# One semaphore for the transposes and one for the products of an expert unit on TensorE

## The chip, the cores and the metric

The kernel runs on one core of a Trainium2 chip. The metric is the device time of one execution in microseconds (us); lower is better. The engines are TensorE (PE in the profile, its weight loads PEld), VectorE (DVE), ScalarE (ACT), GpSimd (POOL) and SyncE (SP). Each has its own instruction queue, worked through in order; between engines only semaphores order the work: an instruction adds to one when it is done, and another engine waits until its count has reached a number.

## What is computed

The reference, cut to what matters (32 sequences of 128 tokens of width 128):

```python
x = x + xattn(layernorm(x), ctx, W_qkv, W_out, b_out)        # 16 heads of 64
def moe(x, Wg, bg, Wgu, bgu, Wd, bd):                        # 16 experts, best 2 per token
    logits = x @ Wg.T + bg
    top_vals, top_idx = top_k(logits, 2); cw = softmax(top_vals) placed at top_idx
    gu = einsum('th,ehf->tef', x, Wgu) + bgu
    gate, up = minimum(gu[..., ::2], 7), clip(gu[..., 1::2], -7, 7)
    gated = (up + 1) * gate * sigmoid(1.702 * gate)
    return einsum('teh,te->th', einsum('tef,efh->teh', gated, Wd) + bd, cw)
x = x + moe(layernorm(x), Wg, bg, Wgu, bgu, Wd, bd)
```

## The kernel before, in words

The first 450 us are attention and routing. Sixteen pairs of sequences are worked through in eight steps `(p, r)` each. The routing gives every token two places in an HBM buffer `places` that is sorted by expert; GpSimd scatters the normalized rows there (`scatter`, L814). Products take operands as a float16 high and a float16 low part, so that three matmuls stand for one product (`three`, L1384 to L1386); `plus_bias` (L1591) puts a matmul for the bias ahead.

**The expert units.** The sorted rows are taken as 40 blocks, 0 to 39. Blocks 0 to 17 have two tiles of 128 rows, each with its expert; from 18 on every third, and the last, has one tile that two experts share. Unit q on TensorE (`expert_steps` at L1617) does four things, each for another block: it turns (transposes) the rows of block q (L1624, counted by `t_mm`), multiplies block q-1 with the gate/up weights (L1591 and L1384 to L1386 on `bias_gu`, `ctx_sb`; `gu_mm`), turns the inner rows `hidden` of block q-3 (L1640, `ht_mm`) and multiplies block q-4 with the down weights (`bias_d`, `w_d`; `d_mm`). Ahead of the gate/up products of every third unit (q-1 divisible by 3) TensorE's queue reads six expert numbers from SBUF (`load_experts`, L1608).

Around it, for unit q:

- ScalarE: `outputs` takes the down products of block q-5 out with the routing weight (`z`, L663), `expert_steps` copies the turned rows of block q (`bT`, L671), the high part of the turned inner rows of block q-3 (`hT`, L677), and makes the sigmoid of block q-1 (`sig`, L682).
- VectorE: glu (L1349) and `hidden` (L1352) of block q-2, gate and up (both L1360) of block q-1, then the low part of the turned inner rows of block q-3 (`hT`, L1365).
- GpSimd: `send` scatters `z` of block q-5 into `results` (L928), one indirect DMA for each tile. Before it, it waits for `t_mm` and `gu_mm` of unit q.
- SyncE loads the rows of the blocks, twelve blocks ahead at most.

**Order.** Nothing is scheduled at run time; the order of each queue is that of the loops. In `over_last` units 0 to 12 stand beside the last attention steps (16,1) to (17,5); TensorE does unit q before step (p, r), ScalarE, VectorE and GpSimd do the step first (ScalarE's `outputs` before it). Units 13 to 15 stand beside the three parts of `table`, in which VectorE makes the table of the blocks from 18 on. After that there are only units, up to 44. Beside the steps GpSimd also scatters the last rows into `places` (`last_rows`, L859 to L865), paced by `t_mm` and `gu_mm`.

TensorE waits ahead of an inner turn of block v for `h_ok` (hidden of v) and `ht_lo`. Up to v = 8 all inner turns use one PSUM bank, and `ht_lo` must have reached v: the low part of block v-1 has been taken out. After that there are two banks and v-1 will do.

At the end `results` is read back, added to x and sent out.

Of the kernel before, what the change touches and what calls it, by code (L numbers as in the profile page):

```python
# [26 lines left out]
ALU = mybir.AluOpType  # L27
# [3 lines left out]
P = 128  # L31
# [9 lines left out]
def xattn_moe_kernel(nc, x, ctx, W_qkv, W_out, b_out, Wg, bg, Wgu, bgu, Wd, bd, out):  # L41
# [32 lines left out]
    with es:  # L74
# [126 lines left out]
        table_cols table_mm table_ok cleared  # L201
        t_mm t_ok gu_mm gate_ok up_ok sig_ok glu_ok h_ok ht_mm ht_hi ht_lo d_mm z_ok
        sum_ok fin_ok fin_sent""".split()
# [81 lines left out]
        def block_live(q, lag):  # L285
            return 0 <= q - lag < BPAIRS
# [222 lines left out]
        def _(act):  # L509
# [147 lines left out]
            def outputs(q, u, i):  # L657
                if block_live(q, 5):
                    wait(act, "d_mm", q - 4)
                    wait_sent(act, q - 5 - NZ)  # L660
                    n = tiles(q - 5)
                    for t in range(n):
                        nc.scalar.activation(z[:, (q - 5) % NZ, t, :], d_bank(q - 5)[:, t * P:(t + 1) * P], ACT.Copy,  # L663
                                             scale=rows_in[:, (q - 5) % NBUF, t, P:P + 1]).then_inc(s["z_ok"], 2 // n)

            def expert_steps(q, u, i):
                if block_live(q, 0):
                    wait(act, "t_mm", q + 1)
                    wait(act, "gu_mm", q - 1)
                    n = tiles(q)  # L670
                    nc.scalar.activation(bT[:, u % 2, 0:n].rearrange("p a b c -> p (a b c)"), t_bank(q)[:, 0:n * 256],  # L671
                                         ACT.Copy).then_inc(s["t_ok"], 1)
                if block_live(q, 3):
                    wait(act, "ht_mm", q - 2)
                    wait(act, "d_mm", q - 4)
                    n = tiles(q - 3) * P
                    nc.scalar.activation(hT[:, (u + 1) % 2, HI, 0:n], ht_bank(q - 3)[:, 0:n], ACT.Copy).then_inc(s["ht_hi"], 1)  # L677
# [14 lines left out]
        def _(pool):  # L692
# [164 lines left out]
            def last_rows(p, r):  # L857

                unit = (p - PAIRS) * STEPS + r - 1  # L859
                for k, (q, row, c) in enumerate(LAST_ROWS.get((p, r), ())):  # L860
                    if k == 0:
                        wait(pool, "t_mm", unit + 1)
                    else:
                        wait(pool, "gu_mm", unit)
                    scatter(q, (row,), (c,))  # L865
# [53 lines left out]
            def send(q, u, i):  # L919
                if block_live(q, 5):  # L920
                    for t in range(tiles(q - 5)):
                        wait(pool, "z_ok", q * 2 - 9 + t if tiles(q - 5) == 2 else q * 2 - 8)
                        if t == 0:
                            wait(pool, "t_mm", min(q + 1, BPAIRS))
                        else:
                            wait(pool, "gu_mm", min(q, BPAIRS))
                        to = rows_in[:, (q - 5) % NBUF, t, P + 1:ROW].bitcast(U32)
# [9 lines left out]
        def _(dve):  # L937
# [406 lines left out]
            def expert_steps(q, u, i):  # L1344
                if block_live(q, 2):
# [4 lines left out]
                    wait(dve, "glu_ok", q - 1)  # L1350
                    wait(dve, "ht_mm", q - 3)
                    nc.vector.scalar_tensor_tensor(out=hidden[:, u % 2, 0:n], in0=up[:, u % 2, 0:n], scalar=1.0 - LIMIT,  # L1352
                                                   in1=glu[:, 0:n, :], op0=ALU.max, op1=ALU.mult).then_inc(s["h_ok"], 1)
                if block_live(q, 1):
                    wait(dve, "gu_mm", q)
                    wait(dve, "h_ok", q - 2)
                    b, n = (u + 1) % 2, tiles(q - 1)
                    bank = gu_bank(q - 1)[:, :].rearrange("p (t c f) -> p t c f", t=2, c=2)
                    for c, (to, most, done) in enumerate(((gate, LIMIT, "gate_ok"), (up, 1.0 + LIMIT, "up_ok"))):
                        nc.vector.tensor_scalar(to[:, b, 0:n], bank[:, 0:n, c, :], scale_from[:, 5:6], most,  # L1360
                                                ALU.mult, ALU.min).then_inc(s[done], 1)
                if block_live(q, 3):
                    wait(dve, "ht_hi", q - 2)
                    n = tiles(q - 3) * P
                    nc.vector.tensor_tensor(hT[:, (u + 1) % 2, LO, 0:n], ht_bank(q - 3)[:, 0:n], hT[:, (u + 1) % 2, HI, 0:n],  # L1365
                                            ALU.subtract).then_inc(s["ht_lo"], 1)

# [13 lines left out]
        def _(pe):  # L1381
# [234 lines left out]

            def expert_steps(q, u, i):  # L1617
                if block_live(q, 0):
                    pe.wait_ge(block_in[u], i * 32 + 32)
                    wait(pe, "t_ok", q if q <= FIRST else q - 1)  # L1620
                    for t in range(tiles(q)):
                        for h in range(2):
                            at = (2 * t + h) * P
                            last = nc.tensor.transpose(t_bank(q)[:, at:at + P], rows16[:, u, t, h * P:(h + 1) * P], ident16[:, :])  # L1624
                    last.then_inc(s["t_mm"], 1)
                if block_live(q, 1):
# [4 lines left out]
                    for t, rows, e in portions(q - 1):  # L1631
                        last = plus_bias(gu_bank(q - 1)[0:rows, t * 256:(t + 1) * 256], bT[:, b, t, HI, 0:rows], bT[:, b, t, LO, 0:rows],
                                         w_gu[:, HI, e, :], w_gu[:, LO, e, :], bias_gu[:, e, :])
                    last.then_inc(s["gu_mm"], 1)
                if block_live(q, 3):
                    v = q - 3
                    wait(pe, "h_ok", v + 1)
                    wait(pe, "ht_lo", v if v <= TWO else v - 1)
                    for t in range(tiles(v)):
                        last = nc.tensor.transpose(ht_bank(v)[:, t * P:(t + 1) * P], hidden[:, v % 2, t, :], ident[:, :])  # L1640
                    last.then_inc(s["ht_mm"], 1)
                if block_live(q, 4):
# [3 lines left out]
                    for t, rows, e in portions(v):  # L1646
                        at = slice(t * P, t * P + rows)
                        last = plus_bias(d_bank(v)[0:rows, t * P:(t + 1) * P], hT[:, v % 2, HI, at], hT[:, v % 2, LO, at],
                                         w_d[:, HI, e, :], w_d[:, LO, e, :], bias_d[:, e, :])
                    last.then_inc(s["d_mm"], 1)  # L1650

# [26 lines left out]
```

## Time and profile before

| | us |
|---|---|
| median of 3 runs | 595.93 (595.03 to 596.62) |
| the profiled execution, its own time | 595.45 |
| its span, first to last instruction | 593.7 |
| busy in the span: PE / PEld | 520.4 (88%) / 444.5 (75%) |
| busy: DVE / ACT / POOL | 521.4 (88%) / 482.3 (81%) / 464.8 (78%) |
| mean granted TensorE clock | 0.971 of full speed |

The profiled execution lasts 595.45 us, of which 593.7 are its span; 1.75 us lie outside. Times below are counted from the span's start. A busy share is an average over stages with different limits, so each stage has to be read for itself. Ends of matmuls are modelled; their starts are the surer number.

### The profile page before, as it was taken

The page shows a single profiled execution, that of the slowest core. Times are in us where ns is not written, and L with a number is a line of the kernel's source. Part 1 is how long each engine was busy: PE and PEld are TensorE (multiplying, and loading weights), DVE is VectorE, ACT ScalarE, POOL GpSimd, SP SyncE. Part 2 cuts the span into 40 slices and gives each one's busy share as a digit, 9 for nine tenths or more (in the row PEclk, how much of TensorE's full clock was granted, in tenths as well). Part 3 has the DMA queues.
Part 4 walks back from the last instruction along what each step waited for, and adds up shares of the span by engine and source line. Part 5 has one row for each costly group of instructions (what it writes and reads, how often), then busy time and mean ns, then how long its engine had stood idle before and what let it go on. Part 6 is the DMA issues. An engine that isn't in the chain of part 4 may idle for free.

```text
span 593.7 us, 20076 instructions
## 1 busy us (share of the span) xinstructions
PE 520.4 (88%) x6712; PEld 444.5 (75%) x6712; DVE 521.4 (88%) x1496; ACT 482.3 (81%) x1364; POOL 464.8 (78%) x567
## 2 busy tenths in 40 slices
PE   1898999999999999999999999999867778999800
PEld 0567889898999998989898899998755556666500
DVE  4779999999999999999999999999997879877606
ACT  0898999999999999999999999999966565766500
POOL 8986766789898988989898898988884577777730
PEclk9899999999999999999999999999999998999955
DMA  9793166129306384930762393075603232333149
GB/s 267 198 328 66 17 197 195 42 54 328 89 12 181 85 270 132 321 87 12 221 198 45 71 322 87 19 236 177 121 20 86 67 95 74 104 91 96 48 125 317
DMA packets 69704, 81.64 MB, mean 138 GB/s; under 512 B 8117, under 2 KB 47565, under 8 KB 69605
## 3 DMA queue, kind: packets, MB, share of 16 engines
q1 hardware_dynamic: 56244, 67.60, 39.8%
q0 software_dynamic: 4352, 8.47, 4.3%
q10 hardware_dynamic: 9008, 4.30, 2.7%
q8 instruction: 57, 0.93, 0.7%
q14 instruction: 43, 0.34, 0.2%
HBM read 18.82 MB, written 46.31 MB: 110 GB/s over the span
## 4 chain that ended last, share of the span: by engine, by line
PE 69%; DVE 14%; ACT 6%; issue 6%; DMA 3%; ACTq 2%; POOL 0%; POOLq 0%; SPq 0%; DVEq 0%
PE bank L1385 16%; PE bank L1384 16%; PE bank L1386 16%; PE bank L1502 8%; PE bank L1550 5%; PE bank L1591 3%; DMA ctx_sb<-results 2%; ACT probs L612 1%; ACTq L511 1%; DVE pT L1251 1%; DVE qmax L1230 1%; PE bank L1640 1%; PE bank L1394 1%; PE bank L1624 1%; PE bank L1529 1%
## 5 line engine op out<-in xcount | busy, mean ns | idle before, releaser
L612 ACT ACTIVATE probs<-bank,nbias 128x128 f32<-128x128 f32 x512 | 146.4, 369 | 4.2
L1251 DVE TENSOR_TENSOR pT<-bank,pT 128x512 f16<-128x512 f32 x128 | 87.2, 681 | 9.4 <-ACT pT L631 6.9
L928 POOL DMA_INDIRECT results<-z,stage x72 | 71.6, 995 | 21.8 <-issue 14.0
L1230 DVE TENSOR_REDUCE qmax<-bank 128x4 f32<-128x512 f32 x128 | 86.8, 678 | 0.6 <-PE bank L1386 0.6
L1384 PE MATMUL bank<-keys,q_pad 128*128 128x128 f16 x480 | 86.6, 219 | 0.0
L1386 PE MATMUL bank<-keys,q_pad 128*128 128x128 f16 x480 | 86.6, 219 | 0.0
L1385 PE MATMUL bank<-keys,q_pad 128*128 128x128 f16 x480 | 86.6, 219 | 0.0
L814 POOL DMA_INDIRECT places<-payload,slots x64 | 66.0, 1032 | 22.4 <-issue 8.7
L1502 PE MATMUL bank<-ident,probs 128*128 128x128 f32 x512 | 78.3, 275 | 4.5 <-DVE pT L1251 4.0
L631 ACT ACTIVATE pT<-bank 128x512 f16<-128x512 f32 x128 | 78.2, 611 | 4.2 <-PE bank L1502 3.4
L1384 PE MATMUL bank<-xT,w_qkv 128*128 128x256 f16 x256 | 70.0, 274 | 0.4 <-DVE q_nat L1259 0.3
L1385 PE MATMUL bank<-xT,w_qkv 128*128 128x256 f16 x256 | 69.9, 273 | 0.0
L1386 PE MATMUL bank<-xT,w_qkv 128*128 128x256 f16 x256 | 69.9, 273 | 0.0
L773 POOL TENSOR_TENSOR keys<-qkf,zeros 128x512 f16<-128x512 f32 x45 | 57.5, 1277 | 9.3 <-ACT qkf L557 8.5
L1385 PE MATMUL bank<-v,pT 128*128 128x65 f16 x512 | 59.6, 193 | 0.0
L1384 PE MATMUL bank<-v,pT 128*128 128x65 f16 x512 | 59.5, 192 | 0.1
L1386 PE MATMUL bank<-v,pT 128*128 128x65 f16 x512 | 59.3, 193 | 0.0
L1502 PEld LDWEIGHTS bank<-ident,probs 128*128 128x128 f32 x512 | 53.9, 141 | 7.0 <-issue 6.1
L1550 PE MATMUL bank<-ident,o_nat 128*128 128x128 f32 x256 | 53.0, 289 | 5.0 <-DVE oT L1227 4.8
L776 POOL TENSOR_TENSOR keys<-qkf,keys 128x512 f16<-128x512 f32 x45 | 53.9, 1198 | 3.5
L1384 PEld LDWEIGHTS bank<-v,pT 128*128 128x128 f16 x512 | 48.8, 99 | 7.8 <-issue 0.3
L1286 DVE TENSOR_TENSOR o_nat<-bank,rsum 128x256 f32<-128x256 f32 x128 | 52.5, 410 | 0.8
(266 smaller groups left out, 1953.4 us busy)
## 6 DMA issues: line engine op xcount, KB each, us to landing
places<-z SPq DMA_DIRECT2D x8, 4160.0 KB, 14.8
q_pad<-q_nat SPq DMA_DIRECT2D x120, 128.0 KB, 2.4
stage<-places SPq DMA_DIRECT2D x64, 65.0 KB, 1.9
ctx_sb<-results SPq DMA_DIRECT2D x14, 256.0 KB, 4.7
ctx_sb<-in_ctx_dram ACTq DMA_DIRECT2D x4, 512.0 KB, 10.6
stage<-in_L_ffn_Wgu_dram SPq DMA_DIRECT2D x1, 2048.0 KB, 9.6
out_dram<-x_sb ACTq DMA_DIRECT2D x7, 256.0 KB, 5.4
stage<-in_L_xattn_W_qkv_dram SPq DMA_DIRECT2D x3, 512.0 KB, 6.7
```

Of the source, the lines that this page charges most:

```text
L612: last = nc.scalar.activation(probs[:, b, k, :], score_bank[b][:, k * P:(k + 1) * P], ACT.Exp, bias=nbias[:, b, k:k + 1], scale=exp_scale)
L631: nc.scalar.activation(pT[:, r % 2, HI, :], pt_bank[:, :], ACT.Copy).then_inc(s["pt_hi"], 1)
L773: nc.gpsimd.tensor_tensor(qk_item(par, t, HI), each, zeros[:, :].rearrange("p (i n) -> p i n", i=2), ALU.add).then_inc(s["qk_high"], 1)
L814: nc.gpsimd.indirect_dma_start(out=places, out_offset=bass.IndirectOffsetOnAxis(ap=slots[:, q % 2, 2 * j + c:2 * j + c + 1], axis=0), in_= ...
L928: nc.gpsimd.indirect_dma_start(out=results, out_offset=bass.IndirectOffsetOnAxis(ap=to, axis=0), in_=z[:, (q - 5) % NZ, t, :], in_offset=None,
L1230: nc.vector.tensor_reduce(qmax[:, r % 2, :], score_bank[r % 2][:, :].rearrange("p (h k) -> p h k", h=4), AX.X, ALU.max).then_inc(s["qmax_o ...
L1251: nc.vector.tensor_tensor(pT[:, r % 2, LO, :], pt_bank[:, :], pT[:, r % 2, HI, :], ALU.subtract).then_inc(s["pt_lo"], 1)
L1384: nc.tensor.matmul(dst, a_hi, b_hi, start=start, stop=False)
L1385: nc.tensor.matmul(dst, a_hi, b_lo, start=False, stop=False)
L1386: return nc.tensor.matmul(dst, a_lo, b_hi, start=False, stop=stop)
L1502: last = nc.tensor.transpose(pt_bank[:, k * P:(k + 1) * P], probs[:, r % 2, k, :], ident[:, :])
L1550: last = nc.tensor.transpose(ot_bank[:, at:at + P], o_nat[:, (r - 5) % 4, k * P:(k + 1) * P], ident[:, :])
```

## The change

TensorE's four counts of a unit become two: `turned`, added to after both turns, and `multiplied`, after both products. For that the inner turn of block q-3 moves ahead of the gate/up products. Every wait for one of the four old counts becomes a wait for the new one in which that work is contained. VectorE's low part (L1365) moves ahead of gate and up.

```diff
-        t_mm t_ok gu_mm gate_ok up_ok sig_ok glu_ok h_ok ht_mm ht_hi ht_lo d_mm z_ok
+        turned t_ok multiplied gate_ok up_ok sig_ok glu_ok h_ok ht_hi ht_lo z_ok
...
             def outputs(q, u, i):
                 if block_live(q, 5):
-                    wait(act, "d_mm", q - 4)
+                    wait(act, "multiplied", q - 1)
...
             def expert_steps(q, u, i):
                 if block_live(q, 0):
-                    wait(act, "t_mm", q + 1)
-                    wait(act, "gu_mm", q - 1)
+                    wait(act, "turned", q + 1)
+                    wait(act, "multiplied", q - 1)
...
                 if block_live(q, 3):
-                    wait(act, "ht_mm", q - 2)
-                    wait(act, "d_mm", q - 4)
+                    wait(act, "turned", q + 1)
+                    wait(act, "multiplied", q - 1)
...
                     if k == 0:
-                        wait(pool, "t_mm", unit + 1)
+                        wait(pool, "turned", unit + 1)
                     else:
-                        wait(pool, "gu_mm", unit)
+                        wait(pool, "multiplied", unit)
                     scatter(q, (row,), (c,))
...
                         if t == 0:
-                            wait(pool, "t_mm", min(q + 1, BPAIRS))
+                            wait(pool, "turned", min(q + 1, BPAIRS))
                         else:
-                            wait(pool, "gu_mm", min(q, BPAIRS))
+                            wait(pool, "multiplied", min(q, BPAIRS))
...
                     wait(dve, "glu_ok", q - 1)
-                    wait(dve, "ht_mm", q - 3)
+                    wait(dve, "turned", q)
...
+                if block_live(q, 3):
+                    wait(dve, "ht_hi", q - 2)
+                    n = tiles(q - 3) * P
+                    nc.vector.tensor_tensor(hT[:, (u + 1) % 2, LO, 0:n], ht_bank(q - 3)[:, 0:n], hT[:, (u + 1) % 2, HI, 0:n],
+                                            ALU.subtract).then_inc(s["ht_lo"], 1)
                 if block_live(q, 1):
-                    wait(dve, "gu_mm", q)
+                    wait(dve, "multiplied", q)
...
-                if block_live(q, 3):
-                    wait(dve, "ht_hi", q - 2)
...
             def expert_steps(q, u, i):
+                last = None
                 if block_live(q, 0):
...
-                    last.then_inc(s["t_mm"], 1)
+                if block_live(q, 3):
+                    v = q - 3
+                    wait(pe, "h_ok", v + 1)
+                    wait(pe, "ht_lo", v if v <= TWO else v - 1)
+                    for t in range(tiles(v)):
+                        last = nc.tensor.transpose(ht_bank(v)[:, t * P:(t + 1) * P], hidden[:, v % 2, t, :], ident[:, :])
+                if last is not None:
+                    last.then_inc(s["turned"], 1)
+                last = None
                 if block_live(q, 1):
                     load_experts(q - 1)
...
-                    last.then_inc(s["gu_mm"], 1)
-                if block_live(q, 3):
-                    v = q - 3
-                    wait(pe, "h_ok", v + 1)
-                    wait(pe, "ht_lo", v if v <= TWO else v - 1)
...
-                    last.then_inc(s["ht_mm"], 1)
                 if block_live(q, 4):
...
-                    last.then_inc(s["d_mm"], 1)
+                if last is not None:
+                    last.then_inc(s["multiplied"], 1)
```

## Rows read from the trace of the kernel before

**Rows 1.** By stretch: length, busy us (instructions) of PE, PEld, DVE, ACT, POOL; clock; DMA.
```profile
470.00:500.00 30.00, 23.38 (x224) 17.42 (x221) 23.89 (x95) 16.68 (x50) 23.25 (x24) 0.94 0.28 80
500.00:560.00 60.00, 54.79 (x514) 38.72 (x515) 46.24 (x130) 39.64 (x117) 45.78 (x47) 1.00 0.32 88
```
**Rows 2.** Timeline of POOL, 440 to 594: start, us, engine, line, work, [idle before, releaser].
```profile
466.30 0.31 POOL L712 TENSOR_SCALAR var_eps<-mv 128x2 f32<-128x2 f32 x1 [1.11 <-DVE mv L1282]
...
470.19 1.13 POOL L928 DMA_INDIRECT results<-z,stage  x1 [0.31 <-DVE payload L1326]
...
491.54 0.96 POOL L814 DMA_INDIRECT places<-payload,slots  x1 [0.30 <-issue]
...
563.93 0.97 POOL L928 DMA_INDIRECT results<-z,stage  x1 [0.31 <-issue]
...
570.31 0.97 POOL L928 DMA_INDIRECT results<-z,stage  x1 [0.30 <-issue]
```
**Rows 3.** The chain that ended last, 564 to 594: start, us, what.
```profile
570.31 2.07 DMA results<-z,stage
```
**Rows 4.** Timeline of PE in unit 28: gate/up products, then the inner turn.
```profile
530.68 0.28 PE L1385 MATMUL bank<-ctx_sb,bT 128*128 x1
530.80 0.27 PE L1386 MATMUL bank<-ctx_sb,bT 128*128 x1
530.91 0.27 PE L1640 MATMUL bank<-ident,hidden 128*128 128x128 f32 x1
```
**Rows 5.** Timeline of PE: the rows' turns that open units 29 and 32.
```profile
531.79 0.27 PE L1624 MATMUL bank<-ident,stage 128*128 128x128 f16 x2
...
539.01 0.27 PE L1624 MATMUL bank<-ident,stage 128*128 128x128 f16 x2
```
**Rows 6.** Timeline of PE: starts of gate/up products in units 4, 7 and 8.
```profile
461.81 0.28 PE L1591 MATMUL bank<-bias_gu,ones 128*128 x1
...
470.83 0.28 PE L1591 MATMUL bank<-bias_gu,ones 128*128 x1 [0.71 <-issue]
...
474.81 0.38 PE L1624 MATMUL bank<-ident,stage 128*128 128x128 f16 x4 [1.05 <-ACT bT L671]
475.14 0.28 PE L1591 MATMUL bank<-bias_gu,ones 128*128 x1
```
**Rows 7.** Timeline of ACT, back to back around unit 5.
```profile
464.65 0.42 ACT L682 ACTIVATE sig<-gate 128x256 f32<-128x256 f32 x1 [0.83 <-DVE gate L1360]
464.97 0.61 ACT L663 ACTIVATE z<-bank,stage 128x128 f32<-128x128 f32 x2
465.48 0.60 ACT L671 ACTIVATE bT<-bank 128x512 f16<-128x512 f16 x1
465.95 0.39 ACT L677 ACTIVATE hT<-bank 128x256 f16<-128x256 f32 x1
```
**Rows 8.** Timeline of DVE in the same stretch: step (16,6), then unit 5.
```profile
464.14 0.48 DVE L1360 TENSOR_SCALAR gate<-bank,scale_from 128x256 f32<-128x256 f32 x1
...
464.93 0.41 DVE L1365 TENSOR_TENSOR hT<-bank,hT 128x256 f16<-128x256 f32 x1
465.26 0.34 DVE L1238 SCALAR_TENSOR_TENSOR x_sb<-bank,fac,x_sb 128x128 f32<-128x128 f32 x1
...
465.91 0.30 DVE L1282 BATCH_NORM_AGGREGATE mv<-stats 128x2 f32<-128x6 f32 x2
466.12 0.41 DVE L1349 TENSOR_TENSOR glu<-gate,sig 128x256 f32<-128x256 f32 x1
466.57 0.42 DVE L1352 SCALAR_TENSOR_TENSOR hidden<-up,glu 128x256 f32<-128x256 f32 x1
```
**Rows 9.** Timeline of DVE later: the last rows' slots, and the table's end.
```profile
488.55 0.21 DVE L1314 TENSOR_REDUCE slots<-picked 128x4 uint32<-128x64 f32 x1
...
496.41 0.21 DVE L1208 TENSOR_SCALAR table_f<-picks 128x1 f32<-128x1 f32 x1
```
**Rows 10.** Timeline of ACT at the end: `z` of block 36.
```profile
560.62 0.62 ACT L663 ACTIVATE z<-bank,stage 128x128 f32<-128x128 f32 x2
```

More of the change, by code:

```diff
@@ L1361, in expert_steps @@
                                                 ALU.mult, ALU.min).then_inc(s[done], 1)
-                if block_live(q, 3):
-                    wait(dve, "ht_hi", q - 2)
-                    n = tiles(q - 3) * P
-                    nc.vector.tensor_tensor(hT[:, (u + 1) % 2, LO, 0:n], ht_bank(q - 3)[:, 0:n], hT[:, (u + 1) % 2, HI, 0:n],
-                                            ALU.subtract).then_inc(s["ht_lo"], 1)
             over_last(nothing, step, expert_steps, table)
@@ L1633, in expert_steps @@
                                          w_gu[:, HI, e, :], w_gu[:, LO, e, :], bias_gu[:, e, :])
-                    last.then_inc(s["gu_mm"], 1)
-                if block_live(q, 3):
-                    v = q - 3
-                    wait(pe, "h_ok", v + 1)
-                    wait(pe, "ht_lo", v if v <= TWO else v - 1)
-                    for t in range(tiles(v)):
-                        last = nc.tensor.transpose(ht_bank(v)[:, t * P:(t + 1) * P], hidden[:, v % 2, t, :], ident[:, :])
-                    last.then_inc(s["ht_mm"], 1)
                 if block_live(q, 4):
```

## The prediction

> **What bounds the kernel now.** I read the stretches first, then the queue that ends last, then the expert units. From 470 us GpSimd is full: in the 60 us from 500 it holds 47 scatters [rows 1], one each 1.28 us, and the gap ahead of each is 0.30 us whoever is named as releaser. So from the first scatter of results at 470.19 to the last at 570.31 [rows 2] its queue runs at its own pace, through results and last rows alike; then the last landing, the reading back and the sending out follow [rows 3]. TensorE is nearly full too, but its work is not what the end hangs on: `z` of block 36 is ready at 560.98 (0.36 us after 560.62, the first of two) [rows 10] and its scatter starts at 563.93 [rows 2], which with the gap of 0.30 leaves 2.65 us. Block 36 is the tightest of the late blocks; those from 12 to 29 have five or more. So the time changes in two ways only: GpSimd's stream starts later or is halted, or the units fall so far behind that its stock of finished blocks runs out.
>
> **The counts themselves.** Of 160 updates 86 are left. I price them at nothing: the last gate/up matmul, which carries one, is followed by the inner turn after 0.11 us, and the matmul before it, which carries none, by 0.12 us [rows 4]. The Trainium skill's page "TensorE: Matmul & The Clock Gate", "The cost: per-tile semaphore tail", says that increments on completion serialize at 26.3 ns each; by it 74 fewer would be an estimated 1.9 us of TensorE's time. The row shows no such tail where an update stands between two matmuls.
>
> **The inner turn moves ahead of the gate/up products.** Its two matmuls cost the same in both places. But it waits for `hidden` of block q-3 and, through block 8, for the low part of the block before, and what waits behind it now is the gate/up products and the reading of the expert numbers. Where that reading is exposed it costs: unit 7, which reads, has 0.71 us of idle TensorE ahead of its gate/up products; unit 8, which doesn't, starts them 0.33 us after its rows' turn, back to back [rows 6]. So some 0.7 us, and the other turn's 0.25 us no longer stands between.
>
> **Gate and up wait for the down products.** Before, gate could start when the gate/up products were done; in unit 28 that is 0.88 us before the next unit opens (530.91 to 531.79 [rows 4, 5]). Now gate starts at the unit's end, the sigmoid 0.51 us after gate, and `z`, behind the sigmoid in ScalarE's queue, 0.32 after that [rows 7, 8]. `z`, which started as soon as its down products were done, so starts 0.83 us later against them. **Low part ahead of gate:** 0.33 us later gate where both are ready (464.93 to 465.26 [rows 8]); it also makes gate wait for what the low part waits for. VectorE's queue holds gate, up and the next glu and `hidden` behind these waits, and ScalarE's sigmoid, `z` and `bT` wait for gate.
>
> **Replay of the units beside the last steps.** I put the old durations into the new order, each start being the latest of its waits. A semaphore takes 0.03 us from VectorE to ScalarE (gate ends 464.62, its sigmoid starts 464.65 [rows 7, 8]); to TensorE I estimate 0.14.
>
> - *Unit 4.* VectorE takes the low part of block 0 right behind `hidden` of block 1 now, and ends it near 462.3; the inner turn of block 1 starts 462.4, then the reading and 0.25 us of the turn: gate/up products start 463.4 instead of 461.81 [rows 6]. The turn that stood behind them is already done, so the unit ends 1.2 us late, 465.35. Gate of block 3, held for that end, starts 465.4 instead of 464.14. Step (16,6) follows it: the statistics `mv` end 467.1 instead of 466.2 [rows 8], and GpSimd's work on them, which nothing else holds, starts 467.2 instead of 466.30 [rows 2]. **GpSimd: +0.9.**
> - *Units 5 and 6* stay 1.2 late. *Unit 7:* the low part of block 3 ends 472.5, the reading is behind it, gate/up products 473.6 instead of 470.83; with the turn's share back, the unit ends 2.0 late.
> - *Unit 8:* ScalarE's high part of block 4 stands behind the copy of the router's `yT`, which TensorE makes only after unit 7; so the low part of block 4 ends 477.45, gate and sigmoid follow it, and `z` of block 3, which the down products wait for, ends 478.8: 2.7 late. *Unit 9:* 2.9. *Unit 10*, with a reading: 3.2. *Unit 11*, whose down products wait for `z` of block 6: 3.7.
> - *Last rows.* Their slots come from VectorE behind unit 11: 492.2 instead of 488.55 [rows 9], done 492.4, scatter not before 492.7. GpSimd by its own delay would be there at 491.54 + 0.9 = 492.4 [rows 2]. The scatter after that waits for unit 12's down products, 493.9, so 494.2, where the queue alone would have it at 493.7 (492.4 + 1.28). **GpSimd: +0.9 becomes +1.5.** The sends before it have 0.7 us or more left.
> - *Units 12 to 15.* VectorE's table ends 4.2 us late (496.41 becomes 500.6 [rows 9]), TensorE waits for it, and unit 16 opens 4.2 late.
>
> **After unit 16.** TensorE took 7.22 us for three units (531.79 to 539.01 [rows 5]), 2.41 each. The new order closes a loop over two engines: gate, 0.51 later sigmoid, 0.32 `z`, 0.51 `bT`, 0.47 high part, 0.43 to the low part, 0.33 next gate [rows 7, 8]: 2.57 us for blocks of two tiles. With one block of three at half the size I estimate 2.57 + 2.13 + 2.08, 2.26 on average, under TensorE's 2.41. While the loop fills, the units lose a little more, 4.2 to 5 us; I take 4.5. `hidden` ends 1.84 us after gate (0.51 and 0.42 for the sigmoid, 0.04, 0.45 from glu to `hidden`, 0.42 [rows 7, 8]) and is needed one unit and 0.3 us later, so the turn mostly finds it ready. Nothing gives the delay back.
>
> **Sum.** At block 36 `z` is late by 4.5 and by 0.83 for the sigmoid ahead of it: 5.33. The cover is 2.65 and GpSimd's own delay 1.5: 4.15. The scatters lose the other 1.2. In all 1.5 + 1.2 = 2.7 us on the profiled execution's 595.45: 598.15. The median of the runs shown, 595.93, lies 0.48 higher, so I forecast 598.6. Ends: a delay of 3 gives no second loss, +1.5; one of 6.5 gives 7.33 - 4.15 + 1.5 = 4.7. The granted clock fell to half for a few us once between 470 and 500 (mean 0.94 [rows 1]), after TensorE had waited; the replay adds waits, and a second fall would cost up to 1 us more. No moved step issues a DMA. SyncE's loads run up to twelve blocks ahead, and a few us on GpSimd leave them early.
>
> **Rivals.**
> *The cover holds.* If the units lose less than 3.3 us (4.15 - 0.83), GpSimd never starves and only the start of its stream counts: +0.2 to +1.5, 596.1 to 597.4, not slower. The mechanism is the reading: if TensorE's queue passes the waiting inner turn and reads the numbers meanwhile, units 4, 7 and 10 keep 0.7 each and the delay is 4.5 - 2.1 = 2.4. For it speaks that in the later units the idle time ahead of these products is shorter; against it unit 7, which shows 0.71 of it exposed [rows 6]. The Trainium skill, "Perfetto Trace Analysis" (the life of a TensorE instruction), says that a TensorE instruction goes into a wait queue and the sequencer is then free for the next one. No row here shows whether the wait for the low part is such a one or holds the sequencer itself.
> *A slower rhythm.* If the loop and TensorE's unit don't interleave, each of the 24 units from 16 on takes 0.1 to 0.2 more: the delay is 7 to 9, the loss 5 to 7.5, 601 to 603.5.
> *No loss or a gain.* Updates that do cost something shorten the units, but GpSimd's pace stays, and it decides as long as the units aren't later than now. Its stream can start earlier only by its idle time ahead of 466.30, 1.11 us [rows 2]: 594.8 at best. If the change does nothing, 595.9.
>
> **Numbers.** Forecast 0.58 (597.5 to 600.6), cover 0.27, slower rhythm 0.10, no loss or gain 0.05. A measurement of this kernel tells 0.3% from no change, 1.8 us: slower is above 597.7, faster below 594.1. Slower: 0.57 + 0.10 = 0.67; same: 0.27, 0.01 and 0.02, 0.30; faster 0.03. The range leaves out the lower third of the cover's case and the gain, and the upper half of the slow rhythm: 596.3 to 602.0.
>
> **What would show it.** In the changed profile: the first scatter of results 0.5 to 1.3 us later; gate/up products of units 4, 7 and 10 with 0.7 us of waiting; the table's end some 4 us later; and for the first time gaps over 0.30 ahead of the late scatters. If these gaps are absent, the cover held. If TensorE's three units take 7.2 us late in the stage, the rhythm is right; if 7.5 or more, the third case. I am wrong from the ground up if GpSimd's stream starts at the old time and the table ends less than 2 us late.

## The result and the profile after

The changed kernel takes 601.98 us (median of 7 runs, 600.88 to 602.51), the kernel before 595.93 (8 runs beside them): ratio 1.0099, 95% interval 1.0082 to 1.0116. The forecast was 598.6 in 596.3 to 602.0. Sign and place were right, the loss of 6.05 us is more than twice the 2.7 forecast. The profiled execution took 601.61 us (span 599.9).

Executions start the expert units up to 1 us earlier or later than one another. So where I compare units or scatters of two kernels, the delay is taken against unit 2's opening (455.66 before, 455.75 after), and is worked out from the starts in the two timelines.

GpSimd's timeline after, as in [rows 2]: start, us, engine, line, work, idle ahead of it and releaser.
```profile
467.24 0.31 POOL L712 TENSOR_SCALAR var_eps<-mv 128x2 f32<-128x2 f32 x1 [1.40 <-DVE mv L1282]
...
471.12 1.00 POOL L928 DMA_INDIRECT results<-z,stage  x1 [0.30 <-PE bank L1386]
...
486.60 0.98 POOL L928 DMA_INDIRECT results<-z,stage  x1 [1.00 <-PE bank L1386]
...
495.19 0.96 POOL L814 DMA_INDIRECT places<-payload,slots  x1 [1.62 <-DVE slots L1314]
...
546.30 0.98 POOL L928 DMA_INDIRECT results<-z,stage  x1 [0.58 <-issue]
...
555.88 0.97 POOL L928 DMA_INDIRECT results<-z,stage  x1 [0.84 <-ACT z L663]
...
563.16 0.97 POOL L928 DMA_INDIRECT results<-z,stage  x1 [1.05 <-ACT z L663]
...
569.93 0.97 POOL L928 DMA_INDIRECT results<-z,stage  x1 [0.49 <-ACT z L663]
...
576.31 0.97 POOL L928 DMA_INDIRECT results<-z,stage  x1 [0.30 <-issue]
```
The stream starts 0.9 us later, as forecast, and its last scatter 6.0 us later. In between it now waits, which it never did before behind the first scatter (no gap over 0.31 us): four times for 0.5 to 1.0 us between 484 and 493 (one is shown), 1.62 us for the slots of the last rows, and four times from 546 on for blocks that are not ready. What follows the last scatter is the old tail: 23.39 us from 570.31 to the end of the span before, 23.59 after.

TensorE in unit 7, against [rows 6]: the rows' turn, the inner turn, the gate/up products, the first down product, the router's turn, then unit 8's rows.
```profile
471.01 0.38 PE L1625 MATMUL bank<-ident,stage 128*128 128x128 f16 x4 [0.27 <-ACT bT L671]
472.86 0.48 PE L1631 MATMUL bank<-ident,hidden 128*128 128x128 f32 x2 [1.46 <-DVE hT L1357]
473.81 0.39 PE L1591 MATMUL bank<-bias_gu,ones 128*128 x1 [0.47 <-DVE up L1365]
473.99 0.42 PE L1384 MATMUL bank<-ctx_sb,bT 128*128 x1
474.21 0.42 PE L1385 MATMUL bank<-ctx_sb,bT 128*128 x1
...
475.49 0.31 PE L1591 MATMUL bank<-bias_d,ones 128*128 x1
...
476.34 0.45 PE L1525 MATMUL bank<-ident,y 128*128 128x128 f32 x2
477.85 0.38 PE L1625 MATMUL bank<-ident,stage 128*128 128x128 f16 x4 [1.05 <-ACT bT L671]
```
Before, the products of this unit started at 470.83 and filled the time in which `hidden` and the low part were made. Now TensorE waits 1.46 us for the low part, then 0.95 us pass to the first product (0.33 in unit 8, which reads no expert numbers), and the products stand 0.21 us apart instead of 0.12 [rows 4]. VectorE at that time: the end of a step's work for the router, `hidden` of block 4, the low part of block 3, then `up`.
```profile
470.83 0.75 DVE L1326 TENSOR_TENSOR payload<-y,payload 128x256 f16<-128x256 f32 x2
471.50 0.41 DVE L1349 TENSOR_TENSOR glu<-gate,sig 128x256 f32<-128x256 f32 x1
471.95 0.43 DVE L1352 SCALAR_TENSOR_TENSOR hidden<-up,glu 128x256 f32<-128x256 f32 x1
472.29 0.42 DVE L1357 TENSOR_TENSOR hT<-bank,hT 128x256 f16<-128x256 f32 x1
...
473.02 0.48 DVE L1365 TENSOR_SCALAR up<-bank,scale_from 128x256 f32<-128x256 f32 x1
```
The inner turn of block 4 needs this `hidden`, which ends at 472.38, only 0.33 us before the low part; in units 4 and 9 the two ends also lie 0.35 and 0.34 us apart. So the one bank up to block 8, which makes the turn wait for the low part too, explains a third of a microsecond in each; the rest of the wait is VectorE coming late.

The stretches after, as in [rows 1] (length, busy us and instructions of PE, PEld, DVE, ACT, POOL, then granted clock, DMA share, GB/s):
```profile
460.00:473.00 13.00, 9.53 (x96) 6.82 (x94) 10.85 (x34) 6.57 (x19) 6.22 (x10) 1.00 0.29 72
473.00:476.50 3.50, 3.03 (x19) 2.22 (x19) 1.34 (x4) 0.93 (x3) 2.58 (x4) 0.51 0.24 59
476.50:483.00 6.50, 3.81 (x35) 2.52 (x33) 2.81 (x9) 2.84 (x8) 5.02 (x5) 1.00 0.32 83
483.00:486.80 3.80, 3.80 (x27) 2.98 (x26) 3.10 (x15) 2.17 (x7) 2.24 (x3) 0.55 0.33 94
486.80:500.00 13.20, 9.77 (x93) 6.51 (x90) 9.78 (x38) 7.03 (x23) 8.85 (x10) 1.00 0.24 69
500.00:560.00 60.00, 53.97 (x510) 36.51 (x509) 48.75 (x143) 36.55 (x115) 45.17 (x47) 1.00 0.32 88
```
The clock falls to 1.2 GHz twice, with units 7 and 9 in it (the kernel before: once, granted 0.50 in 491.0 to 494.4, with unit 13 in it).

`z` of block 36 at the end, against [rows 10]:
```profile
568.81 0.61 ACT L663 ACTIVATE z<-bank,stage 128x128 f32<-128x128 f32 x2
```
It starts 8.19 us later than before; the scatter of it, the one at 569.93 above, 6.0 us later than 563.93 [rows 2].

### The profile page after: what moved, and what is told of

The parts are those of the page before. It is cut to its first block, busy times and chain, and to the rows that moved or that the text cites. A ratio compares the mean times of both kernels' runs of the same rounds, so it can differ in the third digit from the quotient of the medians.

```text
span 599.9 us, 20080 instructions
## 1 busy us (share of the span) xinstructions
PE 526.1 (88%) x6712; PEld 445.4 (74%) x6712; DVE 524.9 (88%) x1496; ACT 479.1 (80%) x1364; POOL 465.3 (78%) x567
## 4 chain that ended last, share of the span: by engine, by line
PE 69%; DVE 14%; issue 6%; ACT 6%; DMA 4%; SPq 0%; POOL 0%; POOLq 0%; ACTq 0%; DVEq 0%
PE bank L1385 16%; PE bank L1384 16%; PE bank L1386 16%; PE bank L1502 8%; PE bank L1550 5%; PE bank L1591 3%; DMA ctx_sb<-results 2%; DMA x_sb<-in_x_dram 2%; ACT probs L612 1%; DVE pT L1251 1%; DVE part_largest L960 1%; PE bank L1631 1%; DVE qmax L1230 1%; PE bank L1394 1%; DVE gate L1365 1%
## 5 line engine op out<-in xcount | busy, mean ns | idle before, releaser
L682 ACT ACTIVATE sig<-gate 128x256 f32<-128x256 f32 (+1 forms) x40 | 15.8, 395 | 48.5 <-DVE gate L1365 48.5
```

## Experiments

The delays of all kernels in one table, in us against unit 2's opening and the kernel before; each is read from one execution, and the ratio from all. "Three" is the mean of three units from 18 to 39 (7.185 before). The ratio is to the kernel before, with its 95% interval.

| kernel | unit 8 | unit 16 | unit 39 | z of 36 | last scatter | three | ratio |
|---|---|---|---|---|---|---|---|
| changed | 2.94 | 6.43 | 7.54 | 8.10 | 5.91 | 7.263 | 1.0099 (1.0082 to 1.0116) |
| e1 inner turn ahead | 3.96 | 7.43 | 8.25 | 8.29 | 6.12 | 7.193 | 1.0129 (1.0111 to 1.0147) |
| e2 low part ahead | 1.06 | 4.33 | 4.83 | 5.63 | 3.43 | 7.197 | 1.0065 (1.0047 to 1.0083) |
| e3 products' counts as one | 0.00 | 1.04 | 2.35 | 2.91 | 0.72 | 7.362 | 1.0016 (1.0003 to 1.0028) |
| e4 e1 and e2 | 2.78 | 5.48 | 6.50 | 6.54 | 4.36 | 7.165 | 1.0099 (1.0074 to 1.0124) |
| e5 reading first | 2.22 | 5.33 | 6.14 | 6.68 | 4.49 | 7.240 | 1.0085 (1.0053 to 1.0117) |
| e6 kept busy | 2.14 | 4.90 | 6.85 | 7.43 | 5.23 | 7.264 | 1.0071 (1.0049 to 1.0093) |
| e7 e1 from unit 16 on | 0.00 | -0.01 | 0.78 | 0.73 | 0.57 | 7.200 | 1.0002 (0.9991 to 1.0013) |
| e8 reading first, before | 0.06 | 0.76 | 0.12 | 0.09 | 0.44 | 7.190 | 1.0000 (0.9987 to 1.0012) |
| e9 e5 and e6 | 1.34 | 4.28 | 5.14 | 5.68 | 3.50 | 7.247 | 1.0047 (1.0030 to 1.0063) |
| e10 scatter ahead, before | 0.01 | -0.02 | -0.06 | -0.09 | -0.42 | 7.187 | 0.9981 (0.9967 to 0.9995) |
| e11 more updates, before | 0.00 | 0.02 | 0.02 | 0.01 | 0.43 | 7.185 | 1.0008 (0.9998 to 1.0019) |
| e12 scatter ahead, changed | 2.49 | 6.22 | 7.74 | 8.29 | 6.09 | 7.213 | 1.0099 (1.0079 to 1.0118) |

In e7, e8 and e11 GpSimd's stream of results starts as before (to 0.01 us) and never waits, and still its last scatter comes 0.4 to 0.6 us later: such differences in that column say nothing where GpSimd does not wait. In e8 the reading stands ahead of the turn that opens a unit, so its unit 16 only seems late.

**Which part of the change costs it: e1 to e4.**

e1: the inner turn alone moves.
```diff
                     last.then_inc(s["t_mm"], 1)
+                if block_live(q, 3):
+                    v = q - 3
...
+                    last.then_inc(s["ht_mm"], 1)
                 if block_live(q, 1):
                     load_experts(q - 1)
...
-                    last.then_inc(s["ht_mm"], 1)
                 if block_live(q, 4):
```


> The kernel before with one edit: TensorE's inner turn stands ahead of its gate/up products; four counts, VectorE's order as before. In the changed kernel unit 18 opens 7.1 us later and the run is 6.1 us longer. Theory A (the order costs it: gate/up products stand behind the inner turn, which until block 8 waits for the low part of the block before): unit 18 opens 4 to 6 us late here, and the time is 598 to 601. Theory B (the shared count costs it: gate waits for the down products): gate still follows the gate/up products, so unit 18 opens at most 2 us late and the time is 595.5 to 597.

Measured 602.77 us, above the expected 598 to 601, with unit 18 8.19 us late instead of 4 to 6: the order alone costs all of the loss, and a little more. In its unit 7 TensorE waits even longer for the inner turn, since the low part of block 3 is made behind gate and up:
```profile
471.80 0.38 PE L1624 MATMUL bank<-ident,stage 128*128 128x128 f16 x4
473.88 0.41 PE L1631 MATMUL bank<-ident,hidden 128*128 128x128 f32 x2 [1.70 <-DVE hT L1365]
474.83 0.28 PE L1591 MATMUL bank<-bias_gu,ones 128*128 x1 [0.55 <-issue]
```

e2: VectorE's low part alone moves.
```diff
+                if block_live(q, 3):
+                    wait(dve, "ht_hi", q - 2)
...
                 if block_live(q, 1):
                     wait(dve, "gu_mm", q)
...
-                if block_live(q, 3):
-                    wait(dve, "ht_hi", q - 2)
```


> The kernel before with one edit: VectorE takes the low part of an inner turn ahead of gate and up; TensorE's order and its four counts as before. Gate now waits for the inner turn, which stands behind the gate/up products, and for ScalarE's high part of it: about 1.3 us later gate in every unit. Theory B (a late gate is what costs): this alone delays unit 18 by 3 us or more and the time is 597.5 to 600. Theory A: only the 0.33 us of the low part matter, unit 18 less than 1.5 us late, 595.5 to 596.8.

Measured 598.94, unit 18 4.74 us late: what was expected by theory B. A gate that waits for the inner turn behind its own unit's products costs too; but this wait isn't in the changed kernel, where the turn comes first.

e3: the two counts of the products become one, and every wait for either becomes a wait for it; the order stays.
```diff
-                    wait(dve, "gu_mm", q)
+                    wait(dve, "multiplied", q)
...
-                    last.then_inc(s["gu_mm"], 1)
+                    if not block_live(q, 4):
+                        last.then_inc(s["multiplied"], 1)
...
-                    last.then_inc(s["d_mm"], 1)
+                    last.then_inc(s["multiplied"], 1)
```


> The kernel before with one edit: gate/up and down products have one count, raised at the unit's last down product; the inner turn stays between them with a count of its own, VectorE's order as before. Gate so waits for the inner turn and the down products. Theory B: unit 18 opens 4 to 7 us late, and the time is 598.5 to 602, near the changed kernel's 602.0. Theory A: unit 18 at most 2 us late, 595.5 to 597.5.

Measured 596.48. Gate behind the down products costs next to nothing up to unit 10 and 0.18 us in three units later on (7.362 against 7.185); nearly all of it goes into GpSimd's cover. In the form that the changed kernel has, theory B falls as the main cause; alone, this count costs 0.16% (0.03 to 0.28).

e4: both moves, four counts.
```diff
+                if block_live(q, 3):
+                    wait(dve, "ht_hi", q - 2)
...
                 if block_live(q, 1):
                     wait(dve, "gu_mm", q)
...
                     last.then_inc(s["t_mm"], 1)
+                if block_live(q, 3):
+                    v = q - 3
...
                 if block_live(q, 1):
                     load_experts(q - 1)
```


> The changed kernel's order of TensorE (rows, inner turn, gate/up, down) and of VectorE (low part ahead of gate), but with the four counts of the kernel before: gate waits for the gate/up products alone, bT for the rows alone, z and the high part for their own. Theory A (order): near the changed kernel, unit 18 opens 5 to 7 us late, 600 to 602. Theory B (shared counts): unit 18 at most 3 us late, 596 to 598.5. If the loss comes from TensorE's clock, which in the changed kernel is 0.50 in 473.0 to 476.3 and 483.1 to 486.7, the stretches at 0.50 will differ with the time: each costs 0.7 to 0.8 us where products stand in it.

Measured 600.66, the changed kernel's ratio within both intervals: the order makes the loss with four counts as with two. With the inner turn ahead, the low part ahead of gate helps (unit 39 at 6.50 instead of 8.25). The clock fell here too, to 0.53 in 472.0 to 475.6 and 0.50 in 482.4 to 485.6, and once more, 0.66 over 505 to 510. What the shared counts add to this order stays open. In the traces the changed kernel's last scatter comes 1.55 us later than here, and e12, with the same order and counts as the changed kernel, agrees with it to 0.2 us. But the trace here is of the shortest of four executions (599.25 to 602.04 us), and the ratios are equal to within some 0.3%. About 0.5 us of the 1.55 are the sigmoid ahead of `z`, shown below; the count `turned` was not tried alone.

**Where the order costs it: e7.**
```diff
+                if block_live(q, 3) and q >= 16:
...
                 if block_live(q, 1):
                     load_experts(q - 1)
...
-                if block_live(q, 3):
+                if block_live(q, 3) and q < 16:
```


> The kernel before with four counts, where the inner turn stands ahead of the gate/up products only from unit 16 on, and behind them up to unit 15. Theory of the first units (the inner turn has to wait only while the last steps of the other stages share the engines): unit 16 opens as before, no delay arises later, 595.3 to 597. Theory of every unit: three units take 7.3 us or more from unit 18 on instead of 7.22, and the time is 598 to 602.

Measured 596.25. From unit 16 on the new order costs 0.7 us once, in units 16 and 17, and 0.1 after that; three units take 7.20. So most of the loss arises in units 4 to 15, where the last steps of the other stages share VectorE and ScalarE with the units and the inner turn has something to wait for.

**The reading: e5 and e8.**

e5, on the changed kernel:
```diff
+                if block_live(q, 1):
+                    load_experts(q - 1)
                 if block_live(q, 3):
                     v = q - 3
                     wait(pe, "h_ok", v + 1)
```


> The changed kernel with one edit: TensorE reads the expert numbers between the rows' turn and the inner turn, so that the reading runs while the inner turn waits. In the changed kernel the gate/up products start 1.03, 0.95 and 0.42 us after the inner turn of units 4, 7 and 10, which read, and 0.33 us after it in unit 8, which does not. If the exposed reading is what the forecast took too small: those three starts come 0.3 us after the inner turn, unit 18 opens 1.4 us or more earlier than the changed kernel's 512.3 and the time is 599.5 to 600.7. If it is not: unit 18 within 0.5 us of it, 601 to 602.5.

In units 4 and 7 the starts are as expected, 0.30 and 0.33 us behind the inner turn; in unit 10 it is 0.45, no better than before. Unit 18 opens 1.24 us earlier against unit 2, less than the 1.4 expected. Unit 7:
```profile
472.82 0.54 PE L1633 MATMUL bank<-ident,hidden 128*128 128x128 f32 x2 [1.47 <-DVE hT L1357]
473.15 0.42 PE L1591 MATMUL bank<-bias_gu,ones 128*128 x1
```
The view of the changed kernel names VectorE's `up` as what released the products of unit 7 (473.81); here they start at 473.15, before that `up` ends (473.45), so it was the reading that held them. The time, 601.69 (599.57 to 602.45), missed what was expected and tells nothing by itself: the profiled execution's last scatter is 1.42 us earlier than the changed kernel's, but what follows it took 25.24 us instead of 23.59. The reading is a real term, of 1.1 us at unit 16, and it was in the forecast.

e8, on the kernel before:
```diff
+                if block_live(q, 1) and (q - 1) // 3 not in (0, FIRST // 3):
+                    load_experts(q - 1)
                 if block_live(q, 0):
                     pe.wait_ge(block_in[u], i * 32 + 32)
```


> The kernel before with one edit: TensorE reads the expert numbers ahead of the rows' turn of the unit that needs them (not for the first and the seventh group). The 0.71 us of idle time ahead of the gate/up products of unit 7 should go, and with it as much in units 10 and 13. If GpSimd's stream sets the end, the units only come earlier and the time stays: 595.0 to 596.3, and the first scatter of results starts at most 0.4 us earlier. If the units set it: 593.5 to 594.5.

Measured 596.33, ratio 1.0000 (0.9987 to 1.0012). Products of unit 7 start 0.54 us earlier, unit 8 opens 0.06 later: in the old order this idle time costs nothing, since the inner turn waits for the low part of block 3 either way (0.35 us before, 0.75 here).

**The clock: e6 and e9.**

e6, on the changed kernel (the bank is written anew by the products that follow, so nothing of the result changes):
```diff
             def expert_steps(q, u, i):
                 last = None
+                if q in {8: 7}:
+                    wait(pe, "up_ok", q - 2)
+                    for _ in range({8: 7}[q]):
+                        nc.tensor.matmul(gu_bank(q - 1)[:, 0:256], ident16[:, :], w_gu[:, HI, 0, :], start=True, stop=True)
...
+                if q in {7: 10, 9: 9}:
+                    wait(pe, "up_ok", q - 2)
+                    for _ in range({7: 10, 9: 9}[q]):
+                        nc.tensor.matmul(gu_bank(q - 1)[:, 0:256], ident16[:, :], w_gu[:, HI, 0, :], start=True, stop=True)
                 if block_live(q, 3):
                     v = q - 3
                     wait(pe, "h_ok", v + 1)
```


> The changed kernel with dummy products added where TensorE waits: 10 in unit 7 and 9 in unit 9 between the rows' turn and the inner turn, and 7 ahead of the rows of unit 8, each 0.12 us at the full clock, into the bank that the next gate/up products overwrite. Clock theory: the granted clock, 0.50 in 473.0 to 476.3 and 483.1 to 486.7 of the changed kernel, stays at 1.00 from 460 to 490; units 7 and 9 each win back 0.7 us, unit 18 opens 1.2 to 1.7 us earlier, and the time is 599.8 to 600.8. Waiting theory (the products wait for VectorE and ScalarE whatever the clock): the clock may stay up, but unit 18 opens within 0.6 us of the changed kernel and the time is 601.3 to 602.8.

Measured 600.80. The clock stays up where it fell, and falls once later, where no dummy stands:
```profile
473.00:476.50 3.50, 2.96 (x27) 2.04 (x25) 1.22 (x3) 1.54 (x5) 2.59 (x4) 1.00 0.26 62
...
483.00:486.80 3.80, 3.05 (x28) 1.83 (x26) 3.29 (x11) 2.88 (x11) 2.88 (x4) 1.00 0.38 98
...
506.00:510.00 4.00, 3.47 (x24) 2.85 (x23) 2.60 (x7) 1.75 (x6) 3.09 (x4) 0.57 0.41 110
```
Unit 16 opens 4.90 us late instead of 6.43: the two stretches cost 1.5 us. The stretch at 506 takes about half of that back: between units 16 and 18 the delay grows by 1.39 us here, by 0.56 in the changed kernel. So unit 18 (6.29) opens only 0.70 us earlier, which lies between the two expectations (1.2 to 1.7, and at most 0.6).

e9 has both edits and further dummies (the cut is against e6):
```diff
-                if q in {7: 10, 9: 9}:
+                if q in {7: 10, 9: 9, 12: 8, 14: 5, 16: 7}:
...
+                if block_live(q, 1):
+                    load_experts(q - 1)
```


> The changed kernel with both earlier edits: the expert numbers read ahead of the inner turn, and dummy products where TensorE waits (units 7, 8 and 9 as before, and 8, 5 and 7 of them ahead of the inner turns of units 12, 14 and 16). Against the second unit, unit 18 opens 7.0 us late in the changed kernel, 5.7 with the reading moved, and about 5.3 with the clock held up to 506. If the two terms add up: 4.2 to 4.8 us late here, no stretch at 0.50 from 460 to 560, and 598.2 to 599.7. If they don't (each hides the other): 5.2 us or more, 599.8 to 601.5.

Measured 598.66, unit 18 at 4.70, both as expected if the terms add up. At unit 16 the reading alone gave 1.10 us and the clock alone 1.53; together they give 2.15, so they add up but for 0.5 us. The clock is at 1.00 throughout:
```profile
460.00:500.00 40.00, 34.26 (x315) 23.40 (x313) 30.16 (x108) 20.92 (x63) 26.31 (x31) 1.00 0.29 77
500.00:560.00 60.00, 56.31 (x524) 38.07 (x524) 48.35 (x135) 36.27 (x114) 44.88 (x46) 1.00 0.32 88
```
and the scatter of block 36 stands to its `z` as in the changed kernel (ScalarE, then GpSimd):
```profile
566.08 0.61 ACT L663 ACTIVATE z<-bank,stage 128x128 f32<-128x128 f32 x2
...
567.20 0.97 POOL L928 DMA_INDIRECT results<-z,stage  x1 [0.70 <-ACT z L663]
```

**What sets the end: e10 and e12.** Both have the same edit, on the kernel before and on the changed one:
```diff
-                if p == PAIRS and r < 6:
+                if p == PAIRS and r <= 6:
                     last_rows(p, r)
...
-                if p > PAIRS or p == PAIRS and r >= 6:
+                if p > PAIRS or p == PAIRS and r >= 7:
                     last_rows(p, r)
```


> The kernel before with one edit on GpSimd alone: the scatter of a last row in step (16,6), at 468.81 in the profile, is queued ahead of that step's statistics (466.30) instead of behind them, into idle time. If GpSimd's stream sets the end: its first scatter of results starts 0.8 to 1.2 us earlier, the units keep their times, the last scatter is 0.6 to 1.2 us earlier, and the time is 594.8 to 595.5, ratio 0.998 to 0.999. If the units set the end: the last scatter stays and the ratio is 1.000 within 0.0005.

Measured 595.03, ratio 0.9981, as expected if GpSimd's stream sets the end. GpSimd's timeline of e10: the scatter fills the idle time ahead of the statistics.
```profile
464.62 0.97 POOL L814 DMA_INDIRECT places<-payload,slots  x1 [0.30 <-issue]
465.67 0.22 POOL L712 TENSOR_SCALAR var_eps<-mv 128x2 f32<-128x2 f32 x1
...
467.85 1.07 POOL L928 DMA_INDIRECT results<-z,stage  x1 [0.63 <-ACT z L663]
...
569.02 0.97 POOL L928 DMA_INDIRECT results<-z,stage  x1 [0.30 <-issue]
```
The first scatter of results is 1.46 us earlier against unit 2, the last only 0.42, less than expected; no gap behind the first is over 0.31, so the rest went into longer scatters: 1.008 us in the mean of all 78 behind the first against 0.994 before. In e7, e8 and e11, whose streams start as before, the mean is 1.000 to 1.002, so the kernel before was profiled in an execution with short scatters; against those three the last scatter of e10 is 0.85 to 1.0 us earlier. Why scatters differ from one execution to another stays open.

> The changed kernel with the same edit on GpSimd as was tried on the kernel before: the scatter of step (16,6) queued ahead of that step's statistics, so that the stream of results starts about 1 us earlier. In the kernel before, where GpSimd never waits after that, it moves the end. If in the changed kernel the late units set the end (GpSimd waits 1.62 us for the slots of the last rows at 495.19 and 0.5 to 1.0 us four times from 546 on): the gain is used up in those waits, the scatter of the last rows stays at 495.0 to 495.4, the last scatter within 0.3 us of 576.3, and the time is 601.3 to 602.6. If its own stream still sets it: the last scatter 0.6 to 1.4 us earlier and 600.4 to 601.2.

Measured 601.84, ratio 1.0099: nothing gained, as the theory of the late units has it. In the changed kernel the waits use the gain up:
```profile
494.13 0.96 POOL L814 DMA_INDIRECT places<-payload,slots  x1 [1.63 <-DVE slots L1314]
...
562.43 0.97 POOL L928 DMA_INDIRECT results<-z,stage  x1 [1.02 <-ACT z L663]
...
575.54 0.97 POOL L928 DMA_INDIRECT results<-z,stage  x1 [0.30 <-issue]
```
Against unit 2's opening the first and the last of these are 0.1 us earlier and 0.2 us later than the changed kernel's 495.19 and 576.31.

**The updates: e11.**
```diff
-                nc.tensor.matmul(dst, ones16[:, 0:a_hi.shape[-1]], bias, start=True, stop=False)
-                return three(dst, a_hi, a_lo, b_hi, b_lo, start=False)
+                nc.tensor.matmul(dst, ones16[:, 0:a_hi.shape[-1]], bias, start=True, stop=False).then_inc(s["spare"], 1)
+                nc.tensor.matmul(dst, a_hi, b_hi, start=False, stop=False).then_inc(s["spare"], 1)
+                nc.tensor.matmul(dst, a_hi, b_lo, start=False, stop=False).then_inc(s["spare"], 1)
+                return nc.tensor.matmul(dst, a_lo, b_hi, start=False, stop=True)
```


> The kernel before with 480 further updates of a count that nobody waits for: on three of the four matmuls of each gate/up and down product, twelve in a unit. By the spacing read from the profile (0.11 us behind a matmul with an update, 0.12 behind one without) they cost nothing: unit 18 opens as before, 595.5 to 596.5. By the Trainium skill's 26.3 ns for each (TensorE: Matmul & The Clock Gate, The cost: per-tile semaphore tail) an estimated 0.3 us a unit more, three units from unit 18 on take 8.1 us instead of 7.2, the late units are 8 to 12 us later, and the time is 600 to 606.

Measured 596.87, ratio 1.0008 (0.9998 to 1.0019). Every unit from 4 to 39 but one opens within 0.02 us of the kernel before, three units take 7.185 us in both. Unit 14 opens 0.97 us earlier: the clock, 0.50 in 491.0 to 494.4 of the kernel before, is 1.00 there, and unit 15 opens as before all the same. The four matmuls of one product, the first three with an update, stand as close as in [rows 4]:
```profile
531.71 0.28 PE L1591 MATMUL bank<-bias_gu,ones 128*128 x1
531.83 0.27 PE L1592 MATMUL bank<-ctx_sb,bT 128*128 x1
531.95 0.28 PE L1593 MATMUL bank<-ctx_sb,bT 128*128 x1
532.06 0.27 PE L1594 MATMUL bank<-ctx_sb,bT 128*128 x1
```

## Why the prediction was right in sign and wrong in size

**Right.** The updates cost nothing: 480 more of them don't move a unit (e11). The Trainium skill's 26.3 ns each ("TensorE: Matmul & The Clock Gate", "The cost: per-tile semaphore tail") would have been an estimated 12.6 us of TensorE's time there. The page measured this on small tiles that run side by side in the array; for these matmuls, one behind the other, the trace shows none of it, and the measurement decides. GpSimd's stream starts 0.85 us later (forecast 0.9). Unit 4 ends 1.2 us late, and so do units 5 and 6. The reading (one number from SBUF, taken apart into six) is exposed behind the inner turn in units 4 and 7, 0.6 to 0.7 us each (e5). In unit 10 it is exposed where the clock is up (1.09 us from the turn to the products in e6, 0.98 in e12, 0.30 in e9, where it is moved), but not at half clock (0.42 in the changed kernel, 0.45 in e5). TensorE's queue does not read past the waiting turn (0.95 us from the turn of unit 7 to its first product, 0.33 with the reading moved), so the rival of the cover falls. Gaps over 0.30 stand ahead of the late scatters.

**The end is a rule of one block.** In every kernel of the table whose late scatters wait, the last scatter is late by the delay of `z` of block 36 less 2.20 us: 8.10 gives 5.90 (5.91 measured), 8.29 gives 6.09 (6.12), 5.63 gives 3.43 (3.43), 2.91 gives 0.71 (0.72), 6.54 gives 4.34 (4.36), 5.68 gives 3.48 (3.50). The early delay of GpSimd drops out: the forecast's "1.5 and 1.2" was in truth 5.33 less 2.65.

**The terms that were mis-sized.** The last scatter was forecast 2.7 us late and came 5.9 late, 3.2 more:

- *The delay at unit 16*: forecast 4.2, measured 6.43. Of the 2.2 between them 1.5 are the two stretches at half clock (e6: 4.90 without them). The forecast had "a second fall would cost up to 1 us more" as an end of the range, not as a term; both falls came behind the new waits (1.46 us in unit 7, 1.27 in unit 9), in units whose products were the latest work. The other 0.7 are the replay's own error: with the clock up (e6), unit 8 opens 2.14 us late, unit 10 3.23, unit 12 4.10, unit 16 4.90, where the replay had 2.0, 2.9, 3.7 and 4.2.
- *The growth behind unit 16*: forecast 0.3, measured 1.1. Three units take 7.263 us instead of 7.185, and units 16 and 17 lose 0.56. The runs split it thus: the order costs 0.7 in units 16 and 17 (e7), and gate behind the down products 0.18 in three units where it stands alone (e3). The rhythm was right to 0.03 us a unit, but seven threes make half a microsecond of it. One execution each does not fix this term well: e12, whose units have the same order and counts, took 7.213 and grew by 1.5, since its clock was at 0.50 in 507.7 to 511.1, as in e6 at 506. The rival of the slower rhythm, with 601 to 603.5, named the right time for a wrong reason; that 601.98 lies in the stated range at all is luck, since the range's upper end came from that rival.
- *The cover*: forecast 2.65, worth 2.20. I took 0.30 us from the end of `z` to its scatter, as between two scatters. When GpSimd really waits for `z`, 0.76 us pass: from 568.81 + 0.36 to 569.93, and in e9 from 566.08 + 0.36 to 567.20.
- *The sigmoid ahead of `z`*: forecast 0.83, measured 0.56 (8.10 less 7.54, `z` of block 36 against unit 39). In the other kernels with one count for the products (e3, e5, e6, e9, e12) it is 0.54 to 0.58, in e1 and e4, which keep two, 0.04.

Together 1.5 + 0.7 + 0.8 + 0.45 - 0.27 = 3.2. With the clock held and the reading moved, the kernel takes 598.66 us (e9).

The slots of the last rows come 5.6 us late (488.55 [rows 9] to 494.2), not 3.65, and the table's end 6.3 (496.41 [rows 9] to 502.7), not 4.2: the same delay of the units, seen elsewhere.

## What to carry to other kernels

Judge a merged count by the order that it forces, not by the number of updates it saves: here 480 further updates cost nothing, and the order cost about 1%. In a stage where the other engines come late, a turn that waits for them belongs behind work that is ready; moving it ahead turns the cover of its wait into idle time. From unit 16 on the same order cost 0.7 us once (e7). Idle time of TensorE can be paid twice, when the clock falls behind it: here that was 1.5 us. Where a queue is fed by later and later blocks, find the one block with the least cover: the end follows that block alone.

## What was not expected of the hardware

- The clock fell in each of the profiled kernels with the inner turn ahead of all products and no dummies: twice between 463 and 488 in the changed kernel, e1, e4 and e5, and once, for about as long in all, in e12 (0.50 in 473.6 to 480.4). Products stood 0.21 us apart in it instead of 0.12. With dummy products in the idle time of 1.5 and 1.3 us ahead of two inner turns, and ahead of unit 8, both falls were gone, and unit 16 opened 1.5 us earlier although TensorE did more.
- The same order does not always bring the same falls: the kernel before and e11, whose units open alike, had one (491.0 to 494.4) and none. There the fall cost nothing: ahead of unit 15 TensorE waits for VectorE's table anyway (0.69 us before), and unit 15 opens alike in both.
- GpSimd starts a scatter 0.30 us behind the one before it, but 0.76 us behind the `z` that it waited for.
- A count raised by three matmuls of four costs TensorE nothing that these traces show: unit 39 opens 0.02 us later after 480 of them.
- From the last scatter to the end of the span the executions took 23.4 to 25.5 us, with the same work: differences of 1 us between kernels are told by the place of the last scatter better than by one time, though that place itself moved by up to 0.6 us with nothing ahead of it changed.
